# Both ends of a batched selective-scan block on one core: first B and C rows spread by TensorE, last output projection begun early

## The chip, the cores and the metric

One core of a Trainium2 chip runs the kernel. The metric is the device time of one execution in microseconds (us), the median over runs. Engines: TensorE (PE; its weight loads are PEld), VectorE (DVE), ScalarE (ACT), GpSimd (POOL) and SyncE (SP), which issues most DMAs.

## The reference

For 8 sequences of 512 steps with model width 256, in fp32:

```
xi, z = split(x @ in_proj_w)                  # 512 channels each
xi = silu(causal_conv4(xi) + conv_b)
dt, B, C = split(xi @ x_proj_w)               # 16, 16, 16
dt = softplus(dt @ dt_proj_w + dt_proj_b);  A = -exp(A_log)
h_t = exp(dt_t * A) * h_(t-1) + (dt_t * xi_t) * B_t      # 16 states per channel
y_t = sum over states of h_t * C_t + D * xi_t
nf = (y * silu(z)) @ out_proj_w;  fg = sigmoid(x @ fg_w + fg_b)
x1 = layernorm(x + fg * x + (1 - fg) * nf)
out = layernorm(x1 + (silu(x1 @ w_gate.T) * (x1 @ w_up.T)) @ w_down.T)   # int weights / 127
```

## The kernel before

Channels lie on the 128 partitions in four blocks k, time on the free axis. A batch is 64 units, unit 16 k + n being state n of block k. For a unit ScalarE computes the decay `dA = exp(dt * A)` into one of 4 PSUM banks, GpSimd the drive `DBu = DtU * Bc[n]`, VectorE the scan over 512 steps and, for 37 of 64 units, the product with `Cc[n]` (GpSimd does the other 27, `POOL_UNITS`); TensorE transposes the product and adds it up in the bank `Y`. `Bc` and `Cc` hold the rows of B and C repeated on all partitions.

Each engine's program is written out by hand: `iteration(b)` walks over s = 0 to 63, and the tables `PE_AT`, `ACT_AT`, `DVE_AT` and `POOL_AT` say at which s the other steps stand: those of batch b (z, feature gate `fg`), those of batch b - 1 (output projection `nf`, norms, gated MLP) and those of batch b + 1 (`xi`, convolution, `x_proj`). An engine runs its list in order, and semaphores stop it where an input or a buffer is not ready. Three PSUM banks, work A, B and C, are handed round by `take`, which waits until the last reader of a bank is done.

**Head.** SyncE issues the loads, ConvW and ConvB (L301) right behind the first half of `Win`. TensorE waits for all of these and for x, then does the four `xi` blocks (L373). ScalarE begins each block's convolution (`first_conv`, L549), VectorE adds three taps to each (`first_tap`, L783), ScalarE applies silu (L554). `x_proj` (L395) gives 48 rows, which `dbl_copy` (L587) brings to the SBUF tile `Dbl`: B and C in rows 0 to 31, dt in rows 32 to 47. `dt_arg` (L404) and `softplus` (L598) make dt. `store_bc` writes `Dbl` to DRAM and `load_bc` (L309) reads B and C back with a broadcast over the partitions, in eight transfers of 1 MB, four states each:

```
source = bc_rows[row + c * CHUNK:row + (c + 1) * CHUNK, :].partition_broadcast(P)
```

From the second batch on, block 0 is convolved on TensorE (`CONV_PE`, diagonal matrices `DiagC`, L383), and its silu reads PSUM.

**Tail.** In the walk after the last batch only the steps of batch b - 1 are left. `gated` (L816) multiplies Y with silu(z), `g_transpose` (L451) and `gt_copy` (L629) make `Gt` block 3, then `out_proj` (L462, L463) does, for each of four tiles of 128 rows,

```
for c in range(NK):
    nc.tensor.matmul(rows, Gt[:, c, t * P:(t + 1) * P], Wout[:, c, :], start=(c == 0), stop=False)
mm = nc.tensor.matmul(rows, Id[:, :], X1[:, b % 2, t, :], start=False, stop=True)
```

VectorE mixes by halves of two tiles (`mix_term` L824, `mix` L832, statistics), then come one variance, one power on GpSimd (L722), one shift (L843), `normalize` over four tiles (L641), two transposes (L472) with copies (L648), the gate and up matmuls (L482), `down` (L492), `residual` (L868), the second norm in the same way and one store of 512 KB (L336).

## Time and profile before

| | us |
|---|---|
| median of 3 runs | 1077.5 (1076.39 to 1078.87) |
| the profiled execution | 1078.59, its span 1076.8 |
| busy in the span: VectorE, GpSimd | 990.1, 955.1 |
| busy in the span: TensorE, ScalarE | 909.0, 641.0 |

The span is the time that the profile covers, the last store included, and start times count from its beginning. An engine's busy time is the sum of its instructions. The timeline lists instructions in order, merging neighbours of one kind ("x12"); a bracket gives the idle time before and what ended it. An fp32 matmul shows as two records. The granted clock of TensorE is 1.00 at 2.4 GHz and 0.50 at 1.2 GHz.

### The profile page before, as it was taken

How to read it: one execution, taken by the hardware profiler on the slowest of the kernel's cores; microseconds unless marked ns; L12 is line 12 of the kernel's file. 1: busy time of each engine (PE TensorE's matmuls, PEld its weight loads, DVE VectorE, ACT ScalarE, POOL GpSimd, SP SyncE). 2: the span in 40 equal slices, each digit the busy share in tenths (PEclk: the TensorE clock that was granted, in tenths of full speed). 3: DMA queues.
4: the chain of work that ended last, by engine and by line, in shares of the span. 5: the costliest groups of instructions: out<-in, count | busy, mean ns of one | idle time of the engine just before them, and what ended most of it. 6: DMA issues, size and time to landing. Idle time of an engine off the chain costs nothing.

```text
span 1076.8 us, 13513 instructions
## 1 busy us (share of the span) xinstructions
PE 909.0 (84%) x4424; PEld 641.4 (60%) x4424; DVE 990.1 (92%) x1271; ACT 641.0 (60%) x948; POOL 955.1 (89%) x780
## 2 busy tenths in 40 slices
PE   5667779799879988799879989799879997798876
PEld 2335556547656576557656576557656586657734
DVE  4899989999999999999999999999999999999522
ACT  4556556846767665856767565956667664654221
POOL 0899999999999999999999999999999999999200
PEclk9766779899989999899999999899998998799889
DMA  6700171004600153003600153003600062000000
GB/s 211 327 1 1 42 259 54 1 1 159 215 1 1 42 216 117 1 1 140 223 12 1 42 194 138 1 1 132 242 0 1 33 244 79 1 1 1 20 0 20
DMA packets 25557, 85.53 MB, mean 79 GB/s; under 512 B 4088, under 2 KB 13950, under 8 KB 17295
## 3 DMA queue, kind: packets, MB, share of 16 engines
q1 hardware_dynamic: 25198, 84.60, 21.3%
q8 instruction: 35, 0.57, 0.2%
q14 instruction: 36, 0.29, 0.1%
q10 hardware_dynamic: 288, 0.07, 0.0%
HBM read 79.94 MB, written 4.72 MB: 79 GB/s over the span
## 4 chain that ended last, share of the span: by engine, by line
POOL 69%; issue 14%; DVE 8%; PE 6%; DMA 1%; ACT 1%; POOLq 0%; SPq 0%; DVEq 0%; ACTq 0%
POOL DBu L731 45%; POOL Prod L739 20%; POOL DtU L717 3%; DVE Prod L795 2%; PE Y L442 2%; DVE dA L795 2%; DVE Prod L804 1%; DVE U L783 1%; POOL Rs L722 1%; PE workC L482 1%; PE workC L462 1%; DVE Ht L857 1%; PE workA L411 0%; DVE FgS L930 0%; PE workB L492 0%
## 5 line engine op out<-in xcount | busy, mean ns | idle before, releaser
L731 POOL TENSOR_TENSOR DBu<-DtU,Bc 128x512 f32<-128x512 f32 x512 | 642.1, 1282 | 3.1 <-DMA Bc<-bc_rows 3.1
L609 ACT ACTIVATE dA<-Dt,NegA 128x512 f32<-128x512 f32 x512 | 337.3, 683 | 220.9 <-DVE Prod L804 217.4
L795 DVE TENSOR_TENSOR_SCAN dA<-dA,DBu 128x512 f32<-128x512 f32 x296 | 358.8, 1218 | 13.1 <-POOL DBu L731 12.6
L442 PE MATMUL Y<-Id,Prod 128*128 128x128 f32 x2048 | 295.0, 294 | 55.2 <-DVE Prod L804 32.7
L442 PEld LDWEIGHTS Y<-Id,Prod 128*128 128x128 f32 x2048 | 254.5, 152 | 125.8 <-DVE Prod L804 48.4
L739 POOL TENSOR_TENSOR Prod<-Prod,Cc 128x512 f32<-128x512 f32 x216 | 278.3, 1288 | 15.1 <-DVE Prod L795 15.0
L795 DVE TENSOR_TENSOR_SCAN Prod<-dA,DBu 128x512 f32<-128x512 f32 x216 | 260.9, 1212 | 3.8 <-ACT dA L609 2.8
L804 DVE TENSOR_TENSOR Prod<-dA,Cc 128x512 f32<-128x512 f32 x296 | 197.8, 669 | 0.0
L482 PE MATMUL workA<-Gt,Wgate 128*128 128x512 f32 x160 | 78.6, 615 | 0.8 <-ACT Gt L648 0.8
L722 POOL TENSOR_TENSOR Rs<-Rs,MinusHalf 128x4 f32<-128x4 f32 x16 | 16.1, 1007 | 69.8 <-DVE Rs L839 69.0
L482 PE MATMUL workB<-Gt,Wup 128*128 128x512 f32 x160 | 76.7, 603 | 0.0
L433 PE MATMUL Y<-Id,Skip 128*128 128x128 f32 x128 | 25.5, 335 | 53.0 <-DVE G L816 46.8
L717 POOL TENSOR_TENSOR DtU<-Dt,U 128x512 f32<-128x512 f32 x32 | 41.6, 1301 | 27.7 <-ACT Dt L598 27.7
L641 ACT ACTIVATE X<-X,Shift,Rs 128x256 f32<-128x256 f32 x64 | 33.2, 589 | 48.8 <-DVE Shift L843 48.8
L433 PEld LDWEIGHTS Y<-Id,Skip 128*128 128x128 f32 x128 | 18.5, 171 | 66.9 <-DVE G L816 52.4
L609 ACT ACT_TABLE_LOAD x44 | 56.5, 1283 | 0.8
L482 PEld LDWEIGHTS workA<-Gt,Wgate 128*128 128x128 f32 x160 | 28.6, 194 | 32.6 <-issue 29.3
L482 PEld LDWEIGHTS workB<-Gt,Wup 128*128 128x128 f32 x160 | 28.7, 193 | 30.5 <-issue 30.5
L373 PE MATMUL workB<-XT,Win 128*128 128x512 f32 x56 | 36.0, 778 | 10.5 <-DVE X L832 10.5
L492 PE MATMUL workC<-Wdown,Ht 128*128 128x256 f32 x192 | 42.9, 380 | 0.8 <-DVE Ht L863 0.8
L492 PE MATMUL workB<-Wdown,Ht 128*128 128x256 f32 x192 | 42.8, 380 | 0.0
L653 ACT ACTIVATE Ht<-workA 128x512 f32<-128x512 f32 x40 | 23.5, 587 | 32.2 <-PE workA L482 32.2
(106 smaller groups left out, 1177.0 us busy)
## 6 DMA issues: line engine op xcount, KB each, us to landing
Bc<-bc_rows SPq DMA_DIRECT2D x32, 1024.0 KB, 6.8
Cc<-bc_rows SPq DMA_DIRECT2D x32, 1024.0 KB, 6.0
XT<-in_xT SPq DMA_DIRECT2D x8, 512.0 KB, 3.6
X<-in_x SPq DMA_DIRECT2D x8, 512.0 KB, 4.0
out_dram<-X SPq DMA_DIRECT2D x8, 512.0 KB, 9.4
Win<-in_in_w SPq DMA_DIRECT2D x2, 512.0 KB, 5.1
...
```

The source lines that it names most:

```text
L373: mm = nc.tensor.matmul(bank[:, :], Win[:, k, j * P:(j + 1) * P], XT[:, b % 2, k, :], start=(k == 0), stop=(k == KM - 1))
L433: mm = nc.tensor.matmul(Y[:, t * P:(t + 1) * P], Skip[:, t * P:(t + 1) * P], Id[:, :], start=(t == 0), stop=False, is_transpose=True, skip ...
L442: mm = nc.tensor.matmul(Y[:, t * P:(t + 1) * P], Prod[:, slot, t * P:(t + 1) * P], Id[:, :], start=False, stop=(n == NS - 1), is_transpose ...
L482: mm = nc.tensor.matmul(bank[:, :], weights[:, k, c * P:(c + 1) * P], X1t[:, k, :], start=(k == 0), stop=(k == KM - 1))
L492: mm = nc.tensor.matmul(W[BANK["down"][t // 2]][:, (t % 2) * DM:(t % 2 + 1) * DM], Ht[:, c, t * P:(t + 1) * P], Wdown[:, c, :], start=(c = ...
L609: nc.scalar.activation(dA[unit % DA_RING][:, :], Dt[:, k, :], ACT.Exp, scale=NegA[:, k, n:n + 1]).then_inc(dA_ready, 1)
L641: ins = nc.scalar.activation(X1[:, b % 2, t, :], X1[:, b % 2, t, :], ACT.Identity, bias=Shift[:, t:t + 1], scale=Rs[:, t:t + 1])
L717: nc.gpsimd.tensor_tensor(DtU[:, k % 2, :], Dt[:, k, :], U[:, b % 2, k, :], ALU.mult).then_inc(dtu_ready, 1)
L731: nc.gpsimd.tensor_tensor(DBu[:, unit % DBU_RING, :], DtU[:, k % 2, :], Bc[:, n, :], ALU.mult).then_inc(dBu_ready, 1)
L739: nc.gpsimd.tensor_tensor(Prod[:, unit % PROD_RING, :], Prod[:, unit % PROD_RING, :], Cc[:, n, :], ALU.mult).then_inc(prod_pool, 1)
L795: nc.vector.tensor_tensor_scan(h, bank, DBu[:, unit % DBU_RING, :], 0.0, ALU.mult, ALU.add).then_inc(h_ready, 1)
L804: nc.vector.tensor_tensor(Prod[:, unit % PROD_RING, :], dA[unit % DA_RING][:, :], Cc[:, n, :], ALU.mult).then_inc(prod_vec, 1)
```

## The change

*Head.* ConvW, ConvB and a_log are issued by ScalarE. The exponential of a_log moves ahead of everything else on ScalarE. In the first batch, too, block 0 is convolved on TensorE, from a copy of xi in `Skip`, and VectorE has 9 taps in place of 12. For the first `EARLY` = 8 states of the first batch, `spread_row` makes each row of B and of C with a matmul, the stationary operand being one column of the identity repeated 128 times, and ScalarE's `spread_copy` brings it to `Bc` or `Cc`; states 0 and 1 (`LEAD` = 2) before the first decay, the others one behind each decay. Only states 8 to 15 go through DRAM. The first skip moves ahead of `dbl_copy`, and a small activation loads the Softplus table there.

*Tail.* In the last batch the feature gates stand at units 40 and 44 instead of 54 and 55, their tanh at 44 and 48; `out_proj_begin` does four of the five matmuls of a tile at units 60 to 63. `finish` replaces the walk after the last batch: the last block's matmul of each tile, both norms and the store by halves, gate and up matmuls in turn over all three banks.

```diff
...
+EARLY, LEAD = 8, 2
...
+        def tanh_of(b):
+            spare = XT[:, (b + 1) % 2, :, :].rearrange("p k t -> p (k t)").rearrange("p (t d) -> p t d", d=DM)
+            return spare if b == BATCH - 1 else TanhF
+
+        def xi_copy_of(b, index):
+            return Skip[:, :] if first(b) else Ht[:, 4 + index % 2, :]
...
-                    (ConvW[:, :, :], conv_w.rearrange("(k p) o t -> p k (o t)", p=P)),
-                    (ConvB[:, :], conv_b),
...
-                    (NegA[:, :, :], a_log.rearrange("(k p) n -> p k n", p=P)),
...
-                for c in range(NS // CHUNK):
+                for c in range(EARLY // CHUNK if first(b) else 0, NS // CHUNK):
...
+                if b == BATCH:
+                    target = rows(out, b - 1, SEQ).rearrange("(t p) d -> p t d", p=P)
+                    for half in (0, 1):
+                        blocks = slice(2 * half, 2 * half + 2)
+                        sp.wait_ge(out_ready, b + half)
+                        sp.dma_start(target[:, blocks, :], X1[:, (b - 1) % 2, blocks, :]).then_inc(stored, 16)
...
+            def spread_row(i):
+                n, of_c = divmod(i, 2)
+                row = n + NS * of_c
+                bank = take(spread_bank(i), spread_copied, 0, 1, i + 1)
+                nc.tensor.matmul(bank[:, :], Id[0:2 * NS, row:row + 1].to_broadcast([2 * NS, P]), Dbl[0:2 * NS, :],
+                                 start=True, stop=True).then_inc(spread_done, 1)
...
-                bank = take(BANK["gt"][k], gt_copied, b, NK, k + 1)
+                bank = take(gt_bank(b, k), gt_copied, b, NK, k + 1)
...
+            def out_proj_begin(b, t):
+                if t == 0:
+                    reach(pe, gt_copied, b, NK, NK - 1)
+                    pe.wait_ge(xn_loaded, level(b, 16, 16))
+                if t % 2 == 0:
+                    take(BANK["nf"][t // 2], mixed, b, 2, t // 2 + 1)
+                rows = W[BANK["nf"][t // 2]][:, (t % 2) * DM:(t % 2 + 1) * DM]
+                nc.tensor.matmul(rows, Id[:, :], X1[:, b % 2, t, :], start=(t % 2 == 0), stop=False, skip_group_check=True)
+                for c in range(NK - 1):
+                    nc.tensor.matmul(rows, Gt[:, c, t * P:(t + 1) * P], Wout[:, c, :], start=False, stop=False,
+                                     skip_group_check=True)
+
+            def out_proj_end(b, t):
+                c = NK - 1
+                rows = W[BANK["nf"][t // 2]][:, (t % 2) * DM:(t % 2 + 1) * DM]
+                mm = nc.tensor.matmul(rows, Gt[:, c, t * P:(t + 1) * P], Wout[:, c, :], start=False, stop=(t % 2 == 1),
+                                      skip_group_check=True)
+                if t % 2:
+                    mm.then_inc(nf_done, 1)
...
+            def finish(b):
+                g_transpose(b, NK - 1)
+                reach(pe, gt_copied, b, NK, NK)
+                for t in range(TB):
+                    out_proj_end(b, t)
+                for half in (0, 1):
+                    bank = take(BANK["x1t"][half], x1t_copied, b, 2, half + 1)
+                    reach(pe, x1_ready, b, 1, 1 + half)
+                    for c in range(KM):
+                        for t in (0, 1):
+                            mm = nc.tensor.transpose(bank[:, (2 * c + t) * P:(2 * c + t + 1) * P],
+                                                     X1[:, b % 2, 2 * half + t, c * P:(c + 1) * P], Id[:, :])
+                    mm.then_inc(x1t_done, 1)
+                for c in range(NC):
+                    hidden(b, c, ffn_bank(b, "gate", c), Wgate, gate_done, silu_g)
+                    hidden(b, c, ffn_bank(b, "up", c), Wup, up_done, hid_ready)
+                for t in range(TB):
+                    down(b, t)
...
+                    if b == BATCH - 1:
+                        for t in steps(PE_AT, "last", s):
+                            out_proj_begin(b, t)
...
+            for j in CONV_PE:
+                conv(b, j)
             x_proj(b)
             dt_arg(b, 0)
+            spread_row(0)
             dt_arg(b, 1)
-            pe.wait_ge(w_post, 16 * LOADS["w_post"])
+            spread_row(1)
+            for i in range(2, 2 * EARLY):
+                spread_row(i)
...
+            def spread_copy(n):
+                for i, dst in ((2 * n, Bc), (2 * n + 1, Cc)):
+                    act.wait_ge(spread_done, i + 1)
+                    nc.scalar.activation(dst[:, n, :], W[spread_bank(i)][:, :], ACT.Copy).then_inc(spread_copied, 1)
...
+            def finish(b):
+                gt_copy(b, NK - 1)
+                for half in (0, 1):
+                    normalize(b, shift1, Rs1, Shift1, x1_ready, half)
+                for half in (0, 1):
+                    reach(act, x1t_done, b, 2, half + 1)
+                    nc.scalar.activation(X1t[:, :, 2 * half * P:2 * (half + 1) * P],
+                                         W[BANK["x1t"][half]][:, :].rearrange("p (c t) -> p c t", c=KM),
+                                         ACT.Copy).then_inc(x1t_copied, 1)
+                for c in range(NC):
+                    gate_tanh(b, c)
+                for half in (0, 1):
+                    normalize(b, shift2, Rs2, Shift2, out_ready, half)
...
+                    if first(b) and s + LEAD < EARLY:
+                        spread_copy(s + LEAD)
+                    closing(b, ending(b, "gt"), ACT_AT, s, gt_copy)
...
-            for dst, src in ((Dcol[:, :], d_skip), (Id[:, :], ident)):
+            for dst, src in ((ConvW[:, :, :], conv_w.rearrange("(k p) o t -> p k (o t)", p=P)), (Id[:, :], ident),
+                             (ConvB[:, :], conv_b), (NegA[:, :, :], a_log.rearrange("(k p) n -> p k n", p=P)),
+                             (Dcol[:, :], d_skip)):
                 act.dma_start(dst, src).then_inc(w_const, 16)
+            act.wait_ge(w_const, 16 * LOADS["w_const"])
+            nc.scalar.activation(NegA[:, :, :], NegA[:, :, :], ACT.Exp).then_inc(a_exp, 1)
             act.wait_ge(up_done, ONE)
             nc.scalar.activation(Shift1[:, :], Eps[:, 0, :], ACT.Silu)
-            act.wait_ge(w_in, 16 * LOADS["w_in"])
             b = 0
             for j in range(NK):
-                first_conv(j)
+                if j in CONV_PE:
+                    xi_copy(b, j)
+                else:
+                    conv_begin(b, j)
             for j in range(NK):
-                first_silu(j)
-            act.wait_ge(w_scan, 16 * LOADS["w_scan"])
-            nc.scalar.activation(NegA[:, :, :], NegA[:, :, :], ACT.Exp).then_inc(a_exp, 1)
+                conv_silu(b, j)
+            skip(b, 0)
+            nc.scalar.activation(Shift1[:, :], Eps[:, 0, :], ACT.Softplus)
             dbl_copy(b)
             softplus(b, 0)
             softplus(b, 1)
+            for n in range(LEAD):
+                spread_copy(n)
             act.wait_ge(a_ready, 1)
...
+                if k == 0 and first(b) and n < EARLY:
+                    pool.wait_ge(spread_copied, 2 * n + 1)
+                elif k == 0 and n % CHUNK == 0:
+                    pool.wait_ge(B_loaded[n // CHUNK], loads_of(n, b))
...
+            def finish(b):
+                rows = (slice(0, 2), slice(2, 4))
+                last_product(b)
+                gated(b, NK - 1)
+                for half in (0, 1):
+                    mix_term(b, half)
+                    mix(b, half)
+                    reach(dve, stats1, b, TB, 2 * half + 2)
+                    aggregate(Stats1, Mv1, mv1, half)
+                    variance(b, mv1, Mv1, 4 * EPS, Rs1, var1, half, rows[half])
+                for half in (0, 1):
+                    row_shift(b, Mv1, Rs1, rs1, Shift1, shift1, half, rows[half])
+                for c in range(NC):
+                    gate_silu(b, c)
+                    gate_up(b, c)
+                for half in (0, 1):
+                    residual(b, half)
+                    reach(dve, stats2, b, TB, 2 * half + 2)
+                    aggregate(Stats2, Mv2, mv2, half)
+                    variance(b, mv2, Mv2, EPS, Rs2, var2, half, rows[half])
+                    row_shift(b, Mv2, Rs2, rs2, Shift2, shift2, half, rows[half])
...
             dve.wait_ge(w_const, 16 * LOADS["w_const"])
-            dve.wait_ge(w_in, 16 * LOADS["w_in"])
             b = 0
-            for j in range(NK):
-                for i in range(TAPS - 1):
-                    first_tap(j, i)
             for index, j in enumerate(CONV_PE):
                 for t in range(TAPS):
                     ins = nc.vector.tensor_scalar(DiagC[:, index * TAPS + t, :], Id[:, :], ConvW[:, j, t:t + 1], None, ALU.mult)
             ins.then_inc(conv_ready, 1)
             dve.wait_ge(a_exp, 1)
             nc.vector.tensor_scalar(NegA[:, :, :], NegA[:, :, :], -1.0, None, ALU.mult).then_inc(a_ready, 1)
+            for step in range(STEPS):
+                tap(b, step)
...
+    "last": (60, 61, 62, 63), "fg_last": (40, 44), "gt_last": (17, 32, 57, 1),
...
+    "fg_last": (44, 48), "gt_last": (24, 37, 60, 6),
...
-LOADS = {"w_in": 3, "w_const": 2, "w_scan": 6, "w_post": 5}
+W_NAMES = "ABC"
+LOADS = {"w_in": 1, "w_const": 5, "w_scan": 5, "w_post": 5}
...
+def spread_bank(i):
+
+    free = min(set(W_NAMES) - set(BANK["v"][:2]))
+    return (free + W_NAMES.replace(free, ""))[i % len(W_NAMES)]
...
+def ffn_bank(b, name, c):
+
+    return W_NAMES[(2 * c + (name == "up")) % len(W_NAMES)] if b == BATCH - 1 else BANK[name][c]
...
+def gt_bank(b, k):
+
+    return min(set(W_NAMES) - set(BANK["nf"])) if (b, k) == (BATCH - 1, NK - 1) else BANK["gt"][k]
...
```

How ScalarE's program moves between the convolution and the first decays. Before (`Dt` is softplus, `dA` the decay):

```order
L554 ACTIVATE U<-U 128x512 x4
L703 ACT_TABLE_LOAD
L703 ACTIVATE NegA<-NegA 128x64
L587 ACTIVATE Dbl<-workC 48x512
L598 ACT_TABLE_LOAD
L598 ACTIVATE Dt<-workC 128x512
L598 ACTIVATE Dt<-workA 128x512
L609 ACT_TABLE_LOAD
L609 ACTIVATE dA<-Dt,NegA 128x512 x2
```

The same place in the changed kernel:

```order
L641 ACTIVATE U<-U 128x512 x3
L658 ACTIVATE Skip<-U,Dcol 128x512
L796 ACT_TABLE_LOAD
L796 ACTIVATE Shift<-Eps 128x4
L653 ACTIVATE Dbl<-workC 48x512
L664 ACTIVATE Dt<-workC 128x512
L664 ACTIVATE Dt<-workA 128x512
L619 ACTIVATE Bc<-workB 128x512
L619 ACTIVATE Cc<-workA 128x512
L619 ACTIVATE Bc<-workC 128x512
L619 ACTIVATE Cc<-workB 128x512
L675 ACT_TABLE_LOAD
```

Skip and the Softplus table now stand ahead of the copy of Dbl, and four copies of spread rows between softplus and the Exp table of the first decay.

TensorE's program at the end of the last batch, before (`Prod` rows are Y additions, four to a unit):

```order
L442 MATMUL Y<-Id,Prod 128x128 x32
L451 MATMUL workC<-Id,G 128x128 x4
L462 MATMUL workC<-Wout,Gt 128x256 x4
L463 MATMUL workC<-X,Id 128x256
L462 MATMUL workC<-Wout,Gt 128x256 x4
L463 MATMUL workC<-X,Id 128x256
```

And in the changed kernel:

```order
L461 MATMUL Y<-Id,Prod 128x128 x4
L493 MATMUL workB<-X,Id 128x256
L495 MATMUL workB<-Wout,Gt 128x256 x3
L461 MATMUL Y<-Id,Prod 128x128 x4
L493 MATMUL workB<-X,Id 128x256
L495 MATMUL workB<-Wout,Gt 128x256 x3
L470 MATMUL workA<-Id,G 128x128 x4
L501 MATMUL workC<-Wout,Gt 128x256 x2
L501 MATMUL workB<-Wout,Gt 128x256 x2
```

Four of the five matmuls of each tile now stand among the last Y additions, the fourth tile's between the last addition and the transposes of G; behind the transposes one matmul per tile is left.

## Rows read from the trace of the kernel before

**Rows 1.** The page, its part 4: engines on the chain that ended last
```profile
POOL 69%; issue 14%; DVE 8%; PE 6%; DMA 1%; ACT 1%; POOLq 0%; SPq 0%; DVEq 0%; ACTq 0%
```

**Rows 2.** Windows: us, busy by engine (instructions), granted clock, DMA share, GB/s
```profile
31.50:60.00 28.50, 16.44 (x53) 8.71 (x52) 28.20 (x26) 11.29 (x16) 28.08 (x20) 0.74 0.60 246
```

**Rows 3.** Timeline of the head: start, us, engine, line, operation [idle before]
```profile
7.21 9.01 PE L373 MATMUL dA<-XT,Win 128*128 128x512 f32 x16 [7.21 <-DMA ConvB<-in_conv_b]
...
12.03 8.99 DVE L783 SCALAR_TENSOR_TENSOR U<-dA,ConvW,U 128x511 f32<-128x511 f32 x12 [9.78 <-ACT U L549]
...
16.94 1.14 ACT L554 ACTIVATE U<-U 128x512 f32<-128x512 f32 x2
...
21.05 0.63 ACT L554 ACTIVATE U<-U 128x512 f32<-128x512 f32 x1 [1.59 <-DVE U L783]
21.70 1.28 ACT L703 ACT_TABLE_LOAD   x1
...
23.16 0.57 ACT L587 ACTIVATE Dbl<-workC 48x512 f32<-48x512 f32 x1
...
24.92 1.91 PE L404 MATMUL workA<-Dbl,Wdt 17*128 17x512 f32 x2
...
26.86 0.60 ACT L598 ACTIVATE Dt<-workA 128x512 f32<-128x512 f32 x1 [1.11 <-PE workA L404]
...
28.77 1.30 ACT L609 ACTIVATE dA<-Dt,NegA 128x512 f32<-128x512 f32 x2
...
30.18 8.70 POOL L731 TENSOR_TENSOR DBu<-DtU,Bc 128x512 f32<-128x512 f32 x7 [3.09 <-DMA Bc<-bc_rows]
...
31.56 2.45 DVE L795 TENSOR_TENSOR_SCAN dA<-dA,DBu 128x512 f32<-128x512 f32 x2 [8.08 <-POOL DBu L731]
...
37.34 1.21 DVE L795 TENSOR_TENSOR_SCAN dA<-dA,DBu 128x512 f32<-128x512 f32 x1
...
45.64 3.66 PE L383 MATMUL workB<-Ht,DiagC 128*128 128x512 f32 x8 [0.29 <-ACT Ht L563]
```

**Rows 4.** The page, its part 6: size, us from issue to landing
```profile
Win<-in_in_w SPq DMA_DIRECT2D x2, 512.0 KB, 5.1
```

**Rows 5.** Windows around dt_arg, same columns as above
```profile
24.00:25.00 1.00, 1.00 (x3) 0.40 (x4) 0.00 (x0) 1.00 (x1) 0.00 (x0) 0.84 0.27 66
26.00:30.00 4.00, 4.00 (x5) 1.18 (x4) 0.00 (x0) 3.11 (x4) 1.09 (x1) 0.50 0.93 330
```

**Rows 6.** Timeline of the tail, same columns as the head
```profile
1003.06 0.68 DVE L804 TENSOR_TENSOR Prod<-dA,Cc 128x512 f32<-128x512 f32 x1
...
1007.16 1.27 DVE L804 TENSOR_TENSOR Prod<-dA,Cc 128x512 f32<-128x512 f32 x2
...
1009.91 0.69 DVE L816 TENSOR_TENSOR G<-Y,G 128x512 f32<-128x512 f32 x1 [1.47 <-PE Y L442]
...
1012.61 3.75 PE L462 MATMUL workC<-Wout,Gt 128*128 128x256 f32 x8 [0.78 <-ACT Gt L629]
...
1019.64 1.89 PE L462 MATMUL workB<-Wout,Gt 128*128 128x256 f32 x8
1019.91 0.69 DVE L824 SCALAR_TENSOR_TENSOR workC<-Ht,workC 128x512 f32<-128x512 f32 x1 [9.31 <-PE workC L463]
...
1024.23 0.69 DVE L824 SCALAR_TENSOR_TENSOR workB<-Ht,workB 128x512 f32<-128x512 f32 x1 [1.83 <-PE workB L463]
...
1027.00 1.01 POOL L722 TENSOR_TENSOR Rs<-Rs,MinusHalf 128x4 f32<-128x4 f32 x1 [23.88 <-DVE Rs L839]
...
1028.24 2.07 ACT L641 ACTIVATE X<-X,Shift,Rs 128x256 f32<-128x256 f32 x4 [15.77 <-DVE Shift L843]
...
1033.17 3.75 PE L482 MATMUL workA<-Gt,Wgate 128*128 128x512 f32 x4 [0.78 <-ACT Gt L648]
...
1068.08 0.69 DVE L868 TENSOR_TENSOR X<-workB,X 128x512 f32<-128x512 f32 x1 [3.42 <-PE workB L492]
...
1073.46 0.38 SPq L336 DMA_DIRECT2D out_dram<-X  x1
```

143 lines of the change are left out of this document (77 added, 66 removed).

## The prediction

> **What bounds the kernel now.** I read the chain of waits first, then the windows, then the timelines of both ends. The chain is 69% GpSimd [rows 1], so the middle is a stream that GpSimd and VectorE feed in turn, and the change leaves it alone; only what delays or shortens an end counts. In the head (until the scans run) both engines are late: GpSimd's first drive starts at 30.18, after 3.09 us of waiting for the broadcast of B, and the first scan at 31.56 [rows 3]. From there VectorE is busy 28.20 of 28.50 us [rows 2]: it has no slack, so a late start of the scans, or a gap in them, is passed on whole. In the tail nothing overlaps: VectorE idles 9.31 us while TensorE does the output projection of the last batch, ScalarE 15.77 us until the first normalization [rows 6].
>
> **The head, up to the row of x_proj copied to SBUF ("Dbl").** Before, TensorE starts at 7.21, on ConvB [rows 3]; the weights themselves landed at about 1.2 + 5.1 = 6.3 [rows 4]. ConvW, ConvB and a_log now go out on ScalarE's queue. Bounds for the new start: 6.35 (Win alone) and 7.5 (the small transfers in among the weights delay them by some tenths). I take 7.0, nearer the row. The Trainium skill (DMA: Bandwidth & Descriptors, Issuing engines are not separate DMA queues) says that transfers of all issuers interleave on the same 16 engines; by that the start would stay at 7.2, and the sum would be 0.2 us worse.
> The four xi blocks take 9.0 us (16 records, [rows 3]): 16.0. The convolution of block 0 on TensorE is four 512-column matmuls, 3.43 us after the 3.66 of [rows 3]: 19.45. VectorE's taps fall from 12 (8.99 us) to 9 (6.7 us) and end at about 20.2, no longer last. But silu runs in order 0 to 3, and block 0's comes first: 0.65 us, then three more starting 0.51 apart and 0.63 long: done at 21.8, against 21.68 before (21.05 + 0.63). The conv block therefore gains nothing: TensorE's conv is late in place of the taps. Next ScalarE does skip (0.65 us; its form is that of silu), the Softplus table (1.28) and a tiny activation (0.2, my estimate from the gap between table load and copy in [rows 3], 1.46 - 1.28), in place of the Exp table and its activation: the copy starts at 23.9 instead of 23.16 and ends at **24.5** instead of 23.73. That is +0.8.
>
> **From Dbl to the first scan.** Call 24.5 D. A 512-column fp32 matmul takes 0.86 us at 2.4 GHz (3.43 / 4) and 1.7 at 1.2 GHz (dt_arg took 1.91 with its end effects, [rows 3]). At full clock: dt_arg(0) is there at D+1.1, spread row 0 at D+2.0, dt_arg(1) at D+2.85, softplus(1) ends at D+3.4 and only then gives back bank A, so spread row 1 ends at D+4.35. ScalarE copies B0 (0.6) by D+4.0, C0 by D+4.95, B1 by D+5.8, C1 by D+6.7; then the Exp table 1.28, then decay(0) 0.69: **D+8.7 = 33.2**. GpSimd indeed gets B0 early (D+4.0 = 28.5 against 30.1), but the scan needs the decay too: the four copies stand ahead of it in ScalarE's queue, where before the decay was done at 29.4 (28.77 + 0.65). First scan 33.25 against 31.56: **+1.7**.
> Then each unit up to the sixth has a decay and two copies on ScalarE, 0.61 + 2 x 0.52 = 1.65 us (a pitch of 0.61 from 1.30 for two decays), and two spread matmuls on TensorE, 1.72, with hand-over 1.78. Scan 4 comes at 33.25 + 4 x 1.78 = 40.4 against 37.34: **+3.0** in all. After it VectorE converts weights for over 3 us, in which ScalarE catches up, so the lag stays at 3.0. GpSimd's drives 2 to 6 wait for copies in the same stretch; it lags by as much, not more. TensorE's Y additions begin some 10 us later, behind the 16 spread matmuls; a ring of eight products covers that. The 4 MB of broadcasts that fall away cost nothing before: after the first drive no row waits for a DMA. Bounds: 0 and +6, the cases of two rivals below.
>
> **The tail.** From the end of product 60 (1003.74, [rows 6]), the path before was 4.7 us to the last product and 1.5 to the last Y addition: 6.2. TensorE now does three begun tiles in between (four matmuls of 256 columns, 1.73 us at full pace: 1.89 for eight records, [rows 6]) and four Y additions of 0.5: 7.3. **+1.1**. The fourth tile stands ahead of the transposes of G: +0.75, of which 0.45 comes back because TensorE has been busy and transposes at full pace: **+0.3**.
> Output projection: before from 1012.61 to 1024.2, partly at half pace (3.75 against 1.89 for eight records), then VectorE's second half, variance and power until the shift at 1028.2: 15.6 us. Now four matmuls of 0.43; half 0 is there after 0.9, then VectorE does two halves of 2.7 each (1024.23 to 1026.9), power and shift 1.25: 7.6. **-8.0**.
> Normalization to first gate matmul: before 4 rows 2.07, transposes, two copies: 4.9 (1028.24 to 1033.17). Now half 0 is normalized while half 1's power runs; left are 2 rows 1.05, four transposes 1.1, one copy 0.6: 3.0. **-1.9**. The gate and up matmuls are bound by TensorE before and after (-0.3 for banks). Last part: after the last down matmul, 4 rows become 2 (-1.0) and the store 256 KB instead of 512 (-0.5; between 0 and -1 of the 3.3 us from 1073.46 to the end of the span). **-1.5**.
> Earlier feature gates (units 40 and 44 instead of 54 and 55) take 4 us of TensorE away before the last units; VectorE hardly waits for TensorE there, so I cost this at nothing; if the G transposes or z ran late for it, up to 1 either way.
> Tail: 1.1 + 0.3 - 8.0 - 1.9 - 0.3 - 1.5 = **-10.3** (bounds -8 and -12).
>
> **Sum.** +3.0 - 10.3 = -7.3 us. The profiled execution took 1078.6 for a span of 1076.8 and would take 1071.3; the median of the runs is 1.1 lower, 1077.5, and gives **1070.2**.
>
> **Rivals.**
> *Clock falls in the spread stage.* The granted clock was 0.84 while dt_arg began and 0.50 (the level of 1.2 GHz) from 26 to 30, although TensorE was busy 4.00 of 4.00 us [rows 5]; before that it had waited for silu and for the copy of Dbl. For it: TensorE again idles for 1 us before dt_arg. Against it: conv and x_proj now keep it busy from 7.0 to 23.6. If it falls for some 6 us, spread row 0, dt_arg(1) and row 1 take 1.7 each: decay(0) at D+11.5, head +5.8, total -4.5: 1073.0. The Trainium skill (TensorE: Matmul & The Clock Gate, What's actually happening) says that the idle state is the slow one and activity releases it; by that the busier start speaks for full clock. The trace agrees for the fall, and less for the release (0.50 through 4.00 busy us).
> *Slower.* TensorE stays at 1.2 GHz through all 16 spread rows, since it waits for bank and copy at each. Then ten rows at 1.72 stand between row 1 and decay(4), which ends at D+25.7 = 50.2 against 37.3: head +12.9, total +2.6: 1080.1. It decides from where scan 4 starts later than 47.6. Against it: rows follow one another without a gap at that pace, and the first xi matmuls rose to full pace after four records.
> *The head is neutral.* GpSimd is the engine of the chain, and its first drive comes earlier; if Win lands at 6.35 and VectorE's lag is taken up by GpSimd's waits later on, the head costs 0.2: 1067.4. Against: VectorE's 28.20 of 28.50.
> *The begun tiles are late.* If TensorE is at half clock over units 60 to 63, three tiles cost 3.4 each and the last Y comes 5 us later: tail -5.5, total -2.5: 1075.0. For it: the clock had fallen by 1012.61 (half pace). Against: the tiles themselves keep TensorE busy.
>
> **Chances.** Forecast 0.55 (1068.5 to 1072); clock falls 0.20; head neutral 0.11; begun tiles late 0.05; slower 0.04; other causes, on either side, 0.05. The range takes in the forecast, most of the second and the third: 1066 to 1074. A measurement tells about 0.2%, 2.2 us, from no change: faster 0.93, same 0.03, slower 0.04.
>
> **What would show it.** Dbl copied near 24.5; the first decay near 33 with four copies ahead of it, ScalarE and not GpSimd the releaser of the first scan; scan 4 near 40.4; spread matmuls of 0.86 us; last Y 7.3 us after product 60; gate matmuls of the tail starting 8.5 us sooner after it; the end of the span 1.5 us sooner after the last down matmul. The prediction is wrong if the first scan starts before 31.6 or after 36, or if the stretch from the last product to the end shrinks by less than 8 us.

## The result and the profile after

| us | before | after |
|---|---|---|
| median of 6 runs each | 1078.05 (1076.39 to 1078.92) | 1084.71 (1083.18 to 1087.61) |
| profiled execution, its span | 1078.59, 1076.8 | 1087.14, 1085.3 |

The change is slower by 0.7%: ratio 1.0067, 95% interval 1.0049 to 1.0085. Forecast were 1070.2 us and a gain with a chance of 0.93. Of the rivals it is the one with 0.04, TensorE at 1.2 GHz through the spread rows, that came, though not for the reason that it gave.

The chain, the page's part 4, still leads over GpSimd, and TensorE's share grew from 6% [rows 1] to 14%:

```profile
POOL 66%; PE 14%; issue 10%; DVE 7%; ACT 1%; DMA 1%; POOLq 0%; DVEq 0%; ACTq 0%; SPq 0%
```

Windows of the head after (columns as in [rows 2]: busy of PE, PEld, DVE, ACT, POOL, then the granted clock):

```profile
28.00:30.00 2.00, 2.00 (x4) 0.91 (x5) 0.00 (x0) 0.89 (x2) 1.55 (x2) 0.68 0.82 332
30.00:40.00 10.00, 10.00 (x13) 3.74 (x13) 3.05 (x3) 6.08 (x10) 3.79 (x3) 0.50 0.97 393
40.00:50.00 10.00, 10.00 (x13) 3.98 (x12) 5.61 (x6) 5.09 (x9) 3.94 (x3) 0.50 0.00 0
60.00:64.00 4.00, 4.00 (x13) 1.85 (x12) 0.57 (x1) 1.97 (x4) 4.00 (x4) 1.00 0.00 0
```

TensorE works without a gap for 20 us, and the clock stays at 0.50. VectorE, busy 28.20 of 28.50 us before [rows 2], is busy 8.66 of these 20. The timeline says what it waits for:

```profile
7.23 9.32 PE L385 MATMUL dA<-XT,Win 128*128 128x512 f32 x16 [7.23 <-DMA Win<-in_in_w]
...
16.39 3.59 PE L395 MATMUL dA<-Skip,DiagC 128*128 128x512 f32 x8
...
24.49 0.59 ACT L653 ACTIVATE Dbl<-workC 48x512 f32<-48x512 f32 x1
...
27.86 1.24 PE L414 MATMUL workA<-Dbl,Id 32*128 32x512 f32 x2 [0.69 <-ACT Dt L664]
...
32.31 1.91 PE L414 MATMUL workA<-Dbl,Id 32*128 32x512 f32 x2
...
34.46 0.69 ACT L675 ACTIVATE dA<-Dt,NegA 128x512 f32<-128x512 f32 x1
...
35.18 1.23 DVE L893 TENSOR_TENSOR_SCAN dA<-dA,DBu 128x512 f32<-128x512 f32 x1 [14.44 <-ACT dA L675]
...
43.28 0.69 ACT L675 ACTIVATE dA<-Dt,NegA 128x512 f32<-128x512 f32 x1
...
46.70 0.69 ACT L675 ACTIVATE dA<-Dt,NegA 128x512 f32<-128x512 f32 x1
...
47.42 1.23 DVE L893 TENSOR_TENSOR_SCAN dA<-dA,DBu 128x512 f32<-128x512 f32 x1 [2.19 <-ACT dA L675]
...
53.77 3.75 PE L385 MATMUL workB<-XT,Win 128*128 128x512 f32 x4 [0.78 <-ACT Cc L619]
...
58.48 0.72 ACT L658 ACTIVATE Skip<-U,Dcol 128x512 f32<-128x512 f32 x1 [3.66 <-PE Y L452]
...
63.43 1.22 DVE L893 TENSOR_TENSOR_SCAN Prod<-dA,DBu 128x512 f32<-128x512 f32 x1 [5.98 <-ACT dA L675]
```

Two spread matmuls and with them two copies and a decay come every 3.42 us (46.70 - 43.28). The first scan is 3.6 us late, scan 4 10.1 (37.34 in [rows 3]). Then the second skip waits 3.66 us for TensorE, whose first addition to Y stands behind all 16 rows and an xi block at half clock; the decays behind it on ScalarE are late, and scan 8 is 15.9 us late. By unit 10 3.6 us of that are given back. Between scans 9 and 10 VectorE does six instructions that prepare the feature gate's bias (`FgS`); they took 8.7 us before and take 4.9 here. The same two casts, before and then after:

```profile
54.06 2.77 DVE L930 CAST FgS<-G 32x512 bf16<-32x512 f32 x2
```

```profile
69.99 0.87 DVE L1055 CAST FgS<-G 32x512 bf16<-32x512 f32 x2
```

Before, GpSimd works beside them all the time; after, it waits from 69.4 to 73.5 us. So this part of the gain is no waiting made up, but VectorE's own work running faster while GpSimd idles. 12.3 us are left at unit 10; it is 13.3 at the end of the first batch and 12.8 at the start of the last.

There another 3 us are lost, at unit 49. The timeline:

```profile
987.33 3.31 PE L429 MATMUL workA<-Win,XT 128*128 128x128 f32 x16 [2.68 <-DVE Ht L957]
...
994.11 1.89 PE L443 MATMUL workC<-Wfg,XT 128*128 128x256 f32 x8
...
996.03 0.60 ACT L702 ACTIVATE XT<-workC 128x512 f32<-128x512 f32 x1 [4.76 <-PE workC L443]
996.53 2.51 ACT L675 ACTIVATE dA<-Dt,NegA 128x512 f32<-128x512 f32 x4
...
997.25 1.23 DVE L893 TENSOR_TENSOR_SCAN dA<-dA,DBu 128x512 f32<-128x512 f32 x1 [2.94 <-ACT dA L675]
```

The second feature gate's tanh (L702) is due on ScalarE at unit 48, but TensorE, held by z, begins the gate's matmuls only at 994.11. The tanh waits 4.76 us, the decays behind it are late, and VectorE idles.

The tail after, in windows and in the timeline:

```profile
1016.00:1019.00 3.00, 1.29 (x8) 0.84 (x8) 3.00 (x7) 1.92 (x4) 1.90 (x2) 0.93 0.01 3
1019.00:1025.00 6.00, 4.95 (x15) 4.13 (x16) 5.69 (x9) 2.08 (x4) 0.38 (x1) 0.50 0.25 87
```

```profile
1019.32 0.67 DVE L904 TENSOR_TENSOR Prod<-dA,Cc 128x512 f32<-128x512 f32 x1
...
1020.96 1.06 PE L493 MATMUL workC<-X,Id 128*128 128x256 f32 x2
...
1021.81 2.77 PE L495 MATMUL workC<-Wout,Gt 128*128 128x256 f32 x6
...
1025.76 1.46 PE L495 MATMUL workC<-Wout,Gt 128*128 128x256 f32 x6
...
1029.86 0.69 DVE L916 TENSOR_TENSOR G<-Y,G 128x512 f32<-128x512 f32 x1 [5.17 <-PE Y L461]
...
1043.39 3.75 PE L521 MATMUL workA<-Gt,Wgate 128*128 128x512 f32 x4 [0.78 <-ACT Gt L728]
...
1078.68 0.69 DVE L968 TENSOR_TENSOR X<-workB,X 128x512 f32<-128x512 f32 x1 [2.25 <-PE workB L531]
```

Product 60 ends at 1019.99. From there to the last Y it takes 9.9 us against 6.2 in [rows 6], from the last Y to the first gate matmul 13.5 against 23.3, from that to the end 41.9 against 43.6. The tail is 7.75 us shorter. In all: +13.2 until unit 48 (12.3 of it the head), +3.0 at unit 49, -7.75, makes the +8.5 between the two spans.

### The profile page after: what moved, and what is told of

Same layout as the page of the kernel before. It is cut to its first block, busy times and chain, and to the rows that moved or that the text cites. A ratio compares the mean times of both kernels' runs of the same rounds, so it can differ in the third digit from the quotient of the medians.

```text
span 1085.3 us, 13607 instructions
## 1 busy us (share of the span) xinstructions
PE 926.6 (85%) x4464; PEld 648.3 (60%) x4464; DVE 984.9 (91%) x1272; ACT 650.1 (60%) x965; POOL 955.8 (88%) x782
## 4 chain that ended last, share of the span: by engine, by line
POOL 66%; PE 14%; issue 10%; DVE 7%; ACT 1%; DMA 1%; POOLq 0%; DVEq 0%; ACTq 0%; SPq 0%
POOL DBu L835 44%; POOL Prod L845 19%; POOL DtU L812 3%; PE Y L461 2%; DVE Prod L893 2%; DVE dA L893 2%; PE workC L521 1%; PE workB L521 1%; PE workC L531 1%; PE dA L385 1%; PE workA L521 1%; PE workB L414 1%; PE workC L414 1%; DVE Prod L904 1%; POOL Rs L818 1%
## 5 line engine op out<-in xcount | busy, mean ns | idle before, releaser
L893 DVE TENSOR_TENSOR_SCAN Prod<-dA,DBu 128x512 f32<-128x512 f32 x216 | 261.1, 1212 | 12.3 <-ACT dA L675 11.0
L521 PE MATMUL workA<-Gt,Wgate 128*128 128x512 f32 x148 | 72.9, 616 | 0.8 <-ACT Gt L728 0.8
L818 POOL TENSOR_TENSOR Rs<-Rs,MinusHalf 128x4 f32<-128x4 f32 (+1 forms) x18 | 16.9, 939 | 63.0 <-DVE Rs L939 62.2
L452 PE MATMUL Y<-Id,Skip 128*128 128x128 f32 x128 | 25.6, 334 | 53.7 <-DVE G L916 47.8
L521 PE MATMUL workB<-Gt,Wup 128*128 128x512 f32 x148 | 71.4, 605 | 0.0
L521 PEld LDWEIGHTS workA<-Gt,Wgate 128*128 128x128 f32 x148 | 26.3, 193 | 29.7 <-issue 27.4
L385 PE MATMUL workB<-XT,Win 128*128 128x512 f32 x56 | 31.6, 692 | 11.6 <-DVE X L932 10.8
L531 PEld LDWEIGHTS workC<-Wdown,Ht 128*128 128x128 f32 x192 | 35.9, 190 | 6.2 <-DVE Ht L963 1.7
```

The lines of the kernel that those rows point to most:

```text
L385: mm = nc.tensor.matmul(bank[:, :], Win[:, k, j * P:(j + 1) * P], XT[:, b % 2, k, :], start=(k == 0), stop=(k == KM - 1))
L452: mm = nc.tensor.matmul(Y[:, t * P:(t + 1) * P], Skip[:, t * P:(t + 1) * P], Id[:, :], start=(t == 0), stop=False, is_transpose=True, skip ...
L521: mm = nc.tensor.matmul(bank[:, :], weights[:, k, c * P:(c + 1) * P], X1t[:, k, :], start=(k == 0), stop=(k == KM - 1))
L531: mm = nc.tensor.matmul(W[BANK["down"][t // 2]][:, (t % 2) * DM:(t % 2 + 1) * DM], Ht[:, c, t * P:(t + 1) * P], Wdown[:, c, :], start=(c = ...
L893: nc.vector.tensor_tensor_scan(h, bank, DBu[:, unit % DBU_RING, :], 0.0, ALU.mult, ALU.add).then_inc(h_ready, 1)
```

## The experiments

All ratios are against the kernel before, run on the same chip; a ratio can differ by up to 0.2% from the quotient of the medians. "After" is the changed kernel. "First scan +3.4" means that in the profile it starts 3.4 us later than in the kernel before. Such a figure is of one execution, and the head does not repeat exactly: in the ten profiles with the new loads and order (the first 64-row one, at a lower clock, left out), TensorE starts between 6.69 and 7.23 and the copy of Dbl ends between 23.9 and 25.6. First the two ends apart.

**The head alone.** Everything of the change but the last batch and the tail:

```diff
-    "last": (60, 61, 62, 63), "fg_last": (40, 44), "gt_last": (17, 32, 57, 1),
...
-                if b == BATCH:
-                    finish(b - 1)
```

> The head of the change with the tail of the kernel before. Theory (the head costs, and the trace of the changed kernel shows 12.3 us at unit 10 of the first batch): 1077.9 + 13 = 1091 us, 1089 to 1093. Rival (the loss comes from the tail or from the last batch): 1077 to 1082.

1090.57 us (1089.23 to 1091.33), ratio 1.0123 [1.0102, 1.0144]. First scan +3.4, scan 4 +9.8, unit 10 +11.8, nothing at unit 49. So the head costs 12 us, and it is not given back in seven batches.

**The tail alone.** Kernel before, with `finish`, the begun tiles and the earlier gates:

```diff
-EARLY, LEAD = 8, 2
...
-LOADS = {"w_in": 1, "w_const": 5, "w_scan": 5, "w_post": 5}
+LOADS = {"w_in": 3, "w_const": 2, "w_scan": 6, "w_post": 5}
```

> The tail of the change with the head of the kernel before. Theory (from product 60 on the changed kernel is 7.8 us shorter, but its last batch loses 3.4 us at unit 49, where ScalarE waits 4.8 us for the second feature gate): 1077.9 - 4.4 = 1073.5 us, 1072 to 1075. Rival (the 3.4 us came only from the late head): 1069 to 1071.

1073.37 us (1071.47 to 1073.87), ratio 0.9958 [0.9946, 0.9971]. The loss of 3 us at unit 49 is here too: it belongs to the tail part.

**No spread rows.** The rest of the head's edits stays:

```diff
-EARLY, LEAD = 8, 2
+EARLY, LEAD = 0, 0
```

> The changed kernel with EARLY = 0: no spread rows, all states through DRAM; block 0's convolution on TensorE, the loads on ScalarE's queue and skip ahead of Dbl stay. Theory (the spread rows are the cost, since Dbl is only 1.35 us late): the first scan near 33, total 1084.7 - 11 = 1073.7 us, 1072 to 1075.5. Rival (loads, convolution and order on ScalarE cost most of the 12.3 us): above 1080.

1073.9 us (1072.04 to 1077.21), ratio 0.9977 [0.9961, 0.9992]. The first scan starts at 31.80 against 31.56 [rows 3]: loads on ScalarE's queue, block 0 on TensorE and the order of skip cost 0.2 us, less than the theory's start near 33. The 11 us to the changed kernel are the spread rows'.

**Wide rows.** The same matmuls with a stationary operand and a Dbl of 128 rows, the added ones zero; same columns, same number, same result:

```diff
-                nc.tensor.matmul(bank[:, :], Id[0:2 * NS, row:row + 1].to_broadcast([2 * NS, P]), Dbl[0:2 * NS, :],
+                nc.tensor.matmul(bank[:, :], Id[:, row:row + 1].to_broadcast([P, P]), Dbl[:, :],
...
+            nc.vector.memset(Dbl[2 * DT_ROW:P, :], 0.0)
```

> The changed kernel with Dbl on 128 partitions (64 to 127 set to zero) and spread matmuls over 128 rows instead of 32, otherwise the same. Theory (with 32-row matmuls TensorE stays at 1.2 GHz however busy; with 128 rows the granted clock returns within some 5 us, as it did after the first xi matmul in both traces): spread matmuls at 0.86 us from about 34, scan 4 near 43, total 1076 to 1081. Rival (the clock does not depend on the rows): clock 0.50 up to 55 us and 1083 to 1087 us.

1077.98 us (1076.63 to 1079.72), ratio 1.0003 [0.9992, 1.0015], 6.7 us less than after for an edit that gives TensorE more rows to work on. Windows of this kernel:

```profile
30.00:34.00 4.00, 4.00 (x6) 1.62 (x5) 0.00 (x0) 1.22 (x3) 1.28 (x2) 0.50 1.01 422
34.00:36.00 2.00, 2.00 (x5) 0.77 (x5) 0.00 (x0) 1.97 (x3) 0.20 (x1) 0.85 1.03 434
36.00:40.00 4.00, 3.77 (x10) 1.51 (x9) 3.04 (x4) 4.00 (x8) 2.52 (x2) 1.00 0.73 277
```

The clock falls here too, but is back at 36. The first scan comes later than in the changed kernel (+5.05), and that although Dbl was ready 0.7 us sooner: 12.2 us behind the end of its copy, against 10.1. Spread row 1 is now at half clock too (2.08 us for 1.24), and row 0, which with 32 rows ran beside the first matmuls of dt_arg (both from 25.2 on; their rows, 0 to 31 and 32 to 48, are apart), now runs behind them (24.56, then 25.58). Scan 4 is at +5.6.

**64 rows.** As wide, with 64 rows in place of 128:

```diff
-                nc.tensor.matmul(bank[:, :], Id[0:2 * NS, row:row + 1].to_broadcast([2 * NS, P]), Dbl[0:2 * NS, :],
+                nc.tensor.matmul(bank[:, :], Id[0:2 * DT_ROW, row:row + 1].to_broadcast([2 * DT_ROW, P]), Dbl[0:2 * DT_ROW, :],
```

> Kernel: the changed kernel with the spread matmuls over 64 partitions (the identity's column and Dbl extended by rows of zeros) instead of 32; the same number of instructions and columns. With 32 rows the clock stayed at 0.50 through 29 us of a busy TensorE and the kernel took 1084.7; with 128 rows it was back at 1.00 after some 7 us and the kernel took 1078.0. Theory (what counts is how much of the array works): 64 rows lie between; either the clock returns later than at 36 us and the time is 1079 to 1083, or it does not return until the 128-row matmuls and the time is that of 32 rows, 1084.7. Rival (any matmul that is not confined to the first 32 rows counts in full): as with 128 rows, 1078.0.

1088.18 us (1085.88 to 1100.89), ratio 1.0122 [1.0063, 1.0181]. The profiled execution was the one of 1100.89, in which the clock was below 1.00 from the xi blocks on, so its rows compare with nothing; its other three took 1085.9 to 1088.4. The same kernel once more, for its rows:

> Kernel: the 64-row kernel once more, for its profile: the profiled execution of the first took 1100.9 us and showed a clock of 0.85 from the xi blocks on, while its three other executions took 1085.9 to 1088.4. Theory (64 rows, like 32, do not bring the clock back): clock 0.50 from 30 us until the 128-row matmuls at some 54 us, span 1084 to 1087. Rival: it comes back before 50 us and the span is under 1083.

1088.21 us, span 1086.4. The window:

```profile
40.00:50.00 10.00, 10.00 (x13) 3.76 (x13) 4.60 (x6) 5.32 (x9) 3.79 (x3) 0.50 0.02 5
```

First scan +5.9, scan 4 +12.4: with half of the 128 rows the clock comes back no more than with a quarter of them. The first scan is late as with wide rows (0.9 us more), and the cadence as slow as with narrow ones, so this kernel is slower than either, which neither the theory (1084.7 at most) nor the rival had said.

**Four states instead of eight.**

```diff
-EARLY, LEAD = 8, 2
+EARLY, LEAD = 4, 2
```

> Kernel: the changed kernel with EARLY = 4: only states 0 to 3 of the first batch are spread by TensorE, 8 spread matmuls instead of 16. Theory (the cost is the cadence of the narrow matmuls at half clock, 3.42 us a unit against 1.2 on VectorE, and the wait of the second skip behind all of them): two units instead of six at that cadence; scan 4 comes where its copies no longer stand ahead, at about +6 to +7 us, and the head keeps +5 to +7: 1078 to 1080. Rival (the loss is set by the late first decay and by skip, and is the same however many rows are spread): 1084.7.

1077.97 us (1076.41 to 1078.74), ratio 0.9999 [0.9990, 1.0008]. First scan +3.1, scan 4 +5.6, unit 10 +4.6, both of the latter a little less than expected. Half the rows save more than half of the head's loss. The second skip, which waited 3.66 us after, waits for nothing in this kernel:

```profile
43.74 0.71 ACT L658 ACTIVATE Skip<-U,Dcol 128x512 f32<-128x512 f32 x1
```

**One state ahead of the first decay**, with wide rows:

```diff
-EARLY, LEAD = 8, 2
+EARLY, LEAD = 8, 1
```

> Kernel: the changed kernel with 128-row spread matmuls and LEAD = 1: one state's copies instead of two stand ahead of the first decay in ScalarE's queue. Theory (the scans start late because the copies stand ahead of the decay): first scan 1.5 to 2 us sooner than the 36.6 of the kernel with LEAD = 2, and the whole 1 to 2 us faster than 1078.0: 1076 to 1077. Rival (TensorE at half clock until 34 us sets the pace, and state 1's copies are only late one unit further on): first scan sooner, scan 4 and the whole unchanged, 1078.0.

1077.47 us (1075.72 to 1078.37), ratio 0.9992 [0.9982, 1.0002]. The first scan came 2.5 us sooner than with wide rows and LEAD = 2 (34.09), and scan 4 2.2 sooner, but unit 10 only 1.2. In this profile the copy of Dbl ended 1.15 us later, so from there to the first scan it is 8.5 us instead of 12.2: the copies ahead of the decay, with the half-clock rows that they wait for, do delay the first scan. How much of that is lost again behind it, and how much is the later Dbl, the two profiles do not tell. Against 1077.98 the whole differs by less than can be told.

**TensorE's idle time filled.** Two matmuls of 128 rows whose result nobody reads, where TensorE waited for the copy of Dbl and for bank A; spread rows narrow as in the change:

```diff
+            def fill():
+                nc.tensor.matmul(xi_bank(b, 0)[:, :], Win[:, 0, 0:P], XT[:, b % 2, 0, :], start=True, stop=True)
+
             x_proj(b)
+            fill()
             dt_arg(b, 0)
             spread_row(0)
             dt_arg(b, 1)
+            fill()
             spread_row(1)
```

> Kernel: the changed kernel with two more matmuls of 128 rows, whose result nobody reads, where TensorE idled: one ahead of dt_arg(0), one between dt_arg(1) and spread row 1. Theory (the narrow matmuls do not hold the clock at 1.00, with or without the idle time ahead of them): the clock falls to 0.50 within the spread rows all the same, units 2 to 7 keep a cadence near 3.4 us, and the time is 1082 to 1085. Rival (the 0.86 us of idle time ahead of row 1 made the clock fall, and the narrow rows were only unable to raise it again): the clock stays at 1.00, a spread matmul takes 0.86 us, the head costs some +3 to +4 and the time is 1075 to 1077.

1082.83 us (1081.26 to 1083.81), ratio 1.0038 [1.0028, 1.0048]. Timeline and windows of this kernel:

```profile
30.03 1.02 PE L414 MATMUL workB<-Dbl,Id 32*128 32x512 f32 x2
...
30.89 1.02 PE L414 MATMUL workA<-Dbl,Id 32*128 32x512 f32 x2
...
31.74 1.63 PE L414 MATMUL workC<-Dbl,Id 32*128 32x512 f32 x2
...
33.18 1.91 PE L414 MATMUL workB<-Dbl,Id 32*128 32x512 f32 x2
```

```profile
30.00:34.00 4.00, 4.00 (x8) 1.59 (x7) 0.28 (x1) 3.49 (x5) 1.26 (x1) 0.75 1.01 424
34.00:36.00 2.00, 2.00 (x4) 0.88 (x3) 1.65 (x2) 1.78 (x4) 1.41 (x2) 0.50 1.02 430
40.00:50.00 10.00, 10.00 (x13) 3.65 (x11) 6.36 (x6) 5.33 (x9) 5.70 (x5) 0.50 0.00 0
```

The first rows run at full pace (one every 0.86 us), and then, at 32 us, the clock falls in the middle of the rows, with TensorE busy in every window from 22 us on. The rival (the gap ahead of row 1 made it fall) is refuted: in this run the narrow matmuls neither bring the clock back nor hold it. First scan +2.2, 8.8 us behind the end of the copy of Dbl, where the prediction had 8.7; scan 4 +7.5, unit 10 +9.5.

**Filled and wide.** Both edits together.

> Kernel: as the one with two filling matmuls, and with the spread matmuls over 128 rows. Theory (idle time makes the clock fall, and wide matmuls hold it): the clock stays at 1.00, the first scan comes at about +2 to +3 and scan 4 at +3 to +4, which are the terms of the prediction; against the 1078.0 of wide rows without filling 2 to 3 us less, 1075 to 1076. Rival (the clock falls whatever TensorE does in this stretch, or the DMA traffic there lowers it): 1078.

1076.30 us (1075.21 to 1080.45), ratio 0.9989 [0.9974, 1.0004].

```profile
30.00:34.00 4.00, 4.00 (x11) 1.71 (x9) 0.00 (x0) 3.17 (x5) 2.06 (x2) 1.00 1.01 424
36.00:40.00 4.00, 4.00 (x11) 1.71 (x10) 3.78 (x5) 4.00 (x9) 3.07 (x4) 1.00 0.71 272
```

```profile
34.63 1.23 DVE L898 TENSOR_TENSOR_SCAN dA<-dA,DBu 128x512 f32<-128x512 f32 x1 [14.23 <-ACT dA L680]
```

The clock stays at 1.00. First scan +3.1 (forecast +1.7), scan 4 at 40.97 = +3.6 (forecast 40.4, +3.0), unit 10 +3.95. With the prediction's assumption of full clock made true, its lag of 3.0 comes out within 1 us. Of the 1.4 us that the first scan is later than forecast, 0.25 are Dbl's (24.75) and 1.1 lie behind it; the filled kernel, which has the same filling matmuls and 32 rows, had only 0.1 there, so they come with the 128 rows, whose row 0 no longer runs beside dt_arg. DMA traffic does not lower the clock either: its share is 1.01 in the first window. The whole is still no faster than the kernel before by more than can be told, although the tail alone gives 4.5 us: even at full clock this head costs 4 us at unit 10, where the one without spread rows costs 0.3.

**The last batch.** Four kernels; the first three are the tail alone with one table each. ScalarE's tanh later (a), begun tiles earlier (b), both (c), and both on the changed kernel with EARLY = 0, LEAD = 0 (d):

```diff
-    "fg_last": (44, 48), "gt_last": (24, 37, 60, 6),
+    "fg_last": (46, 52), "gt_last": (24, 37, 60, 6),
```

```diff
-    "last": (60, 61, 62, 63), "fg_last": (40, 44), "gt_last": (17, 32, 57, 1),
+    "last": (58, 59, 60, 61), "fg_last": (40, 44), "gt_last": (17, 32, 57, 1),
```

> Kernel: the tail part alone (the loads, head and first batch of the kernel before), with ScalarE's tanh of the last batch's two feature gates at units 46 and 52 instead of 44 and 48; TensorE's order is left as it was. Theory: the loss of 3 us at unit 49 of the last batch arises because the second tanh stands in ScalarE's queue ahead of decays that VectorE needs, while TensorE is late with the gate's matmuls; with the tanh four units later nothing waits, the step at unit 49 is gone and the time falls by about 3 us from 1073.4 to 1070.4. Rival (TensorE's own 4 us of gate work delay the Y additions or the transposes of G, wherever the tanh stands): the step stays, 1073.4. Rival (the gate's bank is given back later and z or a transpose waits for it): the step moves to unit 53 or later and keeps most of its size, 1072.5 to 1073.4.

> Kernel: the tail part alone, with the begun tiles of the output projection at units 58 to 61 instead of 60 to 63. Theory: TensorE idled for some 5 us ahead of the first begun tile, the clock had fallen to 0.50, and tiles and additions then piled up in front of the last Y. With tiles from unit 58 on the idle time is filled and only additions stand behind product 63: the last Y comes about 2 us sooner after product 60, about 1071.3. Rival (the first tiles run at half clock wherever they stand, and VectorE's last products set the end in any case): the same, 1073.4. Rival (the tile at unit 58 waits for Gt block 2 or for a bank, and the Y additions behind it wait too, until products fill their ring): slower, 1075.

> Kernel: the tail part alone with both edits of the two runs above. Theory: the two losses are in different places, at unit 49 and behind unit 60, so they add: 1073.4 - 3 - 2 = 1068.4. Rival (one wait hides behind the other, the same TensorE queue being late at both): no better than the better of the two, about 1070.4.

> Kernel: the changed kernel with EARLY = 0 and LEAD = 0 (no spread rows; all of B and C through DRAM; the rest of the head as changed: loads on ScalarE's queue, block 0 convolved on TensorE) and both tail edits. Theory: that head cost nothing measurable against the head before (the kernel without spread rows and the kernel with the tail alone took 1073.9 and 1073.4), so this is 1068.4 to 1069. Rival (the head's different phase moves the waits of the last batch, where it had lost 2.1 us instead of 3.1 at unit 49): 1070 or more.

| kernel | median us | ratio to before, 95% interval |
|---|---|---|
| tail alone | 1073.37 | 0.9958 [0.9946, 0.9971] |
| (a) tanh at 46, 52 | 1067.37 (1066.48 to 1067.56) | 0.9891 [0.9875, 0.9908] |
| (b) tiles at 58 to 61 | 1070.38 (1068.55 to 1070.97) | 0.9918 [0.9903, 0.9933] |
| (c) both | 1067.18 (1066.02 to 1068.16) | 0.9891 [0.9876, 0.9906] |
| (d) both, no spread rows | 1066.67 (1065.41 to 1067.30) | 0.9885 [0.9870, 0.9900] |

(a) gave 6.0 us where 3 were expected. The timeline of (a):

```profile
979.60 1.89 PE L434 MATMUL workC<-Wfg,XT 128*128 128x256 f32 x8
980.18 1.30 ACT L664 ACTIVATE dA<-Dt,NegA 128x512 f32<-128x512 f32 x2 [1.61 <-DVE Prod L887]
980.66 1.22 DVE L878 TENSOR_TENSOR_SCAN dA<-dA,DBu 128x512 f32<-128x512 f32 x1
...
981.52 0.60 ACT L691 ACTIVATE XT<-workC 128x512 f32<-128x512 f32 x1
...
1002.94 0.67 DVE L887 TENSOR_TENSOR Prod<-dA,Cc 128x512 f32<-128x512 f32 x1
...
1004.59 1.46 PE L486 MATMUL workC<-Wout,Gt 128*128 128x256 f32 x6
...
1010.85 0.69 DVE L899 TENSOR_TENSOR G<-Y,G 128x512 f32<-128x512 f32 x1 [2.55 <-PE Y L452]
```

The decays (L664) now go ahead of the second tanh (L691), which waits for nothing, and VectorE does not wait at unit 49: scan 49 follows scan 48 after 2.31 us, 5.44 in the tail alone, 3.1 us less. The rest comes behind it. The first begun tile runs at full pace (1.46 us, 2.77 in the tail alone), and from the end of product 60, 1003.61, to the last Y it takes 7.24 us in place of 9.9: another 2.7. So the place of the tanh had cost twice: by VectorE's wait, and by a TensorE that was at half clock when the begun tiles came. (The edit moves both tanh; the profile shows the wait at the second.) Windows of the tail alone, then of (a):

```profile
1000.00:1010.00 10.00, 6.12 (x30) 4.70 (x29) 9.93 (x18) 5.07 (x9) 4.43 (x4) 0.76 0.05 16
```

```profile
1000.00:1010.00 10.00, 7.84 (x45) 6.49 (x44) 8.30 (x12) 4.99 (x9) 2.87 (x3) 1.00 0.15 52
```

In the tail alone TensorE waited 2.26 and 1.61 us for products ahead of the first begun tile; in (a) no wait from 1000 us to the first begun tile is longer than 1.09.

(b) gave 3.0 us where 2 were expected. It cures the second loss only in part: 8.6 us from product 60 to the last Y, 1.3 less than in the tail alone, and the first gate matmul another 0.7 sooner behind it. Up to unit 49 its profile is only 0.3 us ahead: it gains 1.6 between units 46 and 49, where an edit of units 58 to 61 can have no hand, and had lost 1.3 before, where it has none either. (c) is no better than (a) in the medians, so the theory that 3 and 2 us add is refuted. But the rival, that one loss hides behind the other, holds only in part: from product 60 to the first gate matmul the tail alone takes 23.5 us, (b) 21.5, (a) 20.8 and (c) 19.6. The 1.2 us between (a) and (c) are offset in the one profile of each by 0.6 before and 0.7 behind that stretch. (d) is the fastest kernel here, 18 us below the changed one and 11 below the kernel before; its interval overlaps that of (c), so the head's remaining edits are worth nothing that can be told.

## Why the prediction was wrong

**The step that failed** is "the rate of the spread matmuls": "at full clock", 0.86 us each, and with it the pitch of 1.78 us per unit and "the lag stays at 3.0". Measured: 1.71 us for each matmul from row 2 on, 3.42 for a unit. It made the head +12.3 instead of +3.0, which alone is more than the whole forecast gain of 7.3. With the clock held at 1.00 (filled and wide) the same head came to +3.6 at scan 4 and +3.95 at unit 10: the count of copies, decays and matmuls was right within about 1 us, the clock under it was not. A second term failed too, the earlier feature gates, put at nothing: 3.0 us at unit 49 and 2.6 more up to the last Y. Together 9.3 + 3.0 + 2.6 = 14.9 us; forecast and measured time are 14.5 apart.

The evidence that I had was about another kind of matmul. The xi matmuls that I set against this rival ("rose to full pace after four records") have 128 rows, the spread ones 32. Nor does [rows 5] settle it: of its 4.00 busy us at 0.50, dt_arg with its 17 rows has only the first 0.8, the rest are 128-row matmuls of the next xi block (from 26.75 on), and the clock was back by 32. No row of before shows a long chain of narrow matmuls. I compared how busy TensorE was and not how wide. The rule that I cited (Trainium skill, TensorE: Matmul & The Clock Gate, What's actually happening), that the throttled state is the default and activity releases it, was taken to speak for full clock. The trace of after shows 20 us of unbroken instructions at 0.50, and by that part the rule, read as I read it, and this trace differ.

Point by point:

- *Start of TensorE*: 7.0 taken, 7.23 measured. The weights now take 6.0 us from issue to landing, 5.1 in [rows 4]; with the small loads issued beside them it is 5.4 to 6.0 in all profiles, with the old order 5.0 to 5.1. By the rule of shared engines (Trainium skill, DMA: Bandwidth & Descriptors, Issuing engines are not separate DMA queues) I had the start stay at 7.2. The trace of after agrees, but the nine other profiles with these loads start at 6.69 to 7.16, and the mean of the ten is 7.0.

```profile
Win<-in_in_w SPq DMA_DIRECT2D x2, 512.0 KB, 6.0
```

- *Dbl at 24.5*: 25.08. Of the 0.6 us, 0.2 are the start and 0.3 the xi blocks (9.32 us for 9.0). That the conv block gains nothing, and that skip and the table load push the copy back, was right.
- *First scan*: +1.7 predicted, +3.6 measured: 0.6 from Dbl, the other 1.35 from rows 2 and 3 at half clock (in the filled kernel, where they ran at full pace, 0.1 was left of it). That the decay and not GpSimd's drive is last, behind four copies, was right ([14.44 <-ACT dA]).
- *What stands behind the rows on TensorE*: the prediction priced "a ring of eight products covers that". At 0.50 it did not: the second skip waited 3.66 us, which took the lag from +10.1 to +15.9 for a while and left +12.3.
- *The rival "Slower"* named the clock that came, the threshold (scan 4 behind 47.6) and +12.9, but its reason ("since it waits for bank and copy at each") is not what the trace shows. It got 0.04 because "rows follow one another without a gap"; without a gap they did follow, at half clock. That its +12.9 lies near the 12.3 is luck: scan 4 came at 47.42, +10.1, and the rest was made by the second skip and the casts.
- *Earlier feature gates*, "I cost this at nothing": 3.1 us directly and 2.7 by the begun tiles, as (a) shows against the tail alone. I looked at TensorE's time alone and left out ScalarE, where a tanh with a fixed place in the queue waits for TensorE with four decays behind it.
- *Last Y*: +1.1 predicted, +3.7 measured. Without the late tanh, (a), it is 7.24 against 6.17: +1.1. The term was right for the clock that it assumed, and the rival "begun tiles late" was what happened in a mild form, one tile instead of three.
- *Output projection to first gate matmul*: -8.0, -1.9 and +0.3, -9.6 predicted, -9.7 measured (13.53 for 23.26).
- *The rest of the tail*: -0.3 and -1.5 predicted, -1.7 measured. Together the tail gave -7.75 of the -10.3, outside the bound of -8 by the one term of the last Y.

Not settled: the 13.2 us at unit 48 are 0.9 more than the head's 12.3; kernels that are the same in the middle batches differ there by up to 1 or 2 us in their profiles (the tail alone and its variant with tables changed in the last batch only, by 1.7 at unit 32 of the last batch, ahead of any step that differs), so I put no cause to it. The 1.3 us that (b) loses before unit 46 and the 1.6 that it has back by unit 49 may be of the same kind. Which property of a wide matmul brings the clock back, and from how many rows between 64 and 128 on, is not shown. That it is GpSimd's work that slows the casts is read from when they coincide; no run was made for it.
